# The half blocks of a tile's three products taken behind each other on TensorE

## The edit

TensorE's loop now goes over tiles and no longer over products. In each tile it takes the full blocks of MID, then the half blocks of MID, DOWN and UP, then the full blocks of DOWN, then those of UP. So the half blocks of UP, with their waits for the copy in `sides` and for the rows of the tile before, stand ahead of the full blocks of DOWN, and DOWN is done only after them. The matmul for the means of the next group moves with it, and stands between the full blocks of DOWN and those of UP of the sixth tile. The other engines' programs are as they were.

```diff
-            for m in range(PARTS * CHUNKS):
-                n, part = divmod(m, PARTS)
-                k, r = n // TILES, m % RING
+            for n in range(CHUNKS):
+                mid, down, up = [PARTS * n + part for part in (MID, DOWN, UP)]
                 g, tile = divmod(n, GROUP_CHUNKS)
 
-                if g + 1 < NG and (tile, part) == (GROUP_CHUNKS - 3, UP):
+                if g + 1 < NG and tile == GROUP_CHUNKS - 2:
+                    average_vars(g + 1)
+
+                after(pe, half_ready, n)
+                pe.wait_ge(weights_ready, n // TILES + 1)
+                pe.wait_ge(lo_ready, mid + 1)
+                full_blocks(mid, True, False)
+                half_blocks(mid, False, True).then_inc(part_done, 1)
+                after(pe, rows_ready, SUB * (n - 1) + DOWN)
+                half_blocks(down, True, False)
+                after(pe, rows_ready, SUB * (n - 1) + UP)
+                half_blocks(up, True, False)
+                full_blocks(down, False, True).then_inc(part_done, 1)
+                if g + 1 < NG and tile == GROUP_CHUNKS - 3:
                     average_means(g + 1)
-                if g + 1 < NG and (tile, part) == (GROUP_CHUNKS - 2, MID):
-                    average_vars(g + 1)
-
-                if part == MID:
-                    after(pe, half_ready, n)
-                    pe.wait_ge(weights_ready, k + 1)
-                else:
-                    after(pe, rows_ready, SUB * (n - 1) + part)
-                pe.wait_ge(lo_ready, m + 1)
-                if m % 2 == 0:
-                    full_blocks(m, True, False)
-                    mm = half_blocks(m, False, True)
-                else:
-                    half_blocks(m, True, False)
-                    mm = full_blocks(m, False, True)
-                mm.then_inc(part_done, 1)
+                full_blocks(up, False, True).then_inc(part_done, 1)
```

## The program it belongs to

```python
# x: (8, 8, 1024, 1024) float32; per core (8, 1024, 1024)
def _L0_conv_ref(x, w):                      # w: (8, 1, 13, 13)
    xp = jnp.pad(x, ((0, 0), (0, 0), (6, 6), (6, 6)), mode='reflect')
    return lax.conv_general_dilated(xp, w, window_strides=(1, 1), padding='VALID',
        dimension_numbers=('NCHW', 'OIHW', 'NCHW'), feature_group_count=8)

def _L1_conv_ref(x, weight, bias):           # weight: (8, 8, 3, 3)
    w = binarize(weight)                     # sign(weight) * mean|weight| per output channel
    xp = jnp.pad(x, ((0, 0), (0, 0), (1, 1), (1, 1)), mode='edge')
    return lax.conv_general_dilated(xp, w, window_strides=(1, 1), padding='VALID',
        dimension_numbers=('NCHW', 'OIHW', 'NCHW')) + bias[None, :, None, None]

x = x + _L0_conv_ref(_gn(x), L0_conv_w)      # _gn: 4 groups of 2 channels
x = x + _L1_conv_ref(_gn(x), L1_conv_weight, L1_conv_bias)
```

## The kernel as it stood

| what | value |
|---|---|
| time, median of 3 | 601.43 us |
| span of the profiled execution | 603.2 us (slowest core; all cores 593.1 to 603.2) |
| TensorE (PE) busy | 527.9 us, 88% |
| VectorE (DVE) busy | 504.3 us, 84% |
| ScalarE (ACT) busy | 410.9 us, 68% |
| full blocks, L473 | x1152, idle before them 7.9 us, most of it 5.6 us for the first weights |
| half blocks, L489 and L491 | x288 each, idle before them 3.1 and 0.0 us |

### Profiler output for the unedited kernel

How to read it: one execution, slowest core, us unless ns; L and a number is a source line. 1 busy time by engine, 2 the same in 40 slices (tenths; PEclk the granted TensorE clock), 3 DMA queues, 4 the chain that set the end, 5 groups by cost and what they waited for, 6 DMA issues and landing times.

```text
span 603.2 us, 8078 instructions; the slowest of 8 cores (593.1 to 603.2 us)
## 1 busy us (share of the span) xinstructions
PE 527.9 (88%) x2914; PEld 237.5 (39%) x2914; DVE 504.3 (84%) x584; ACT 410.9 (68%) x453; POOL 130.9 (22%) x69
## 2 busy tenths in 40 slices
PE   0009999999999999999999999489999999998996
PEld 0003343334443434444344443135555555444453
DVE  3779999889999899998889874389888878876894
ACT  0036776787877686877868783399888756767770
POOL 1305234434425243444444310000000000000000
PEclk9999999999999999999999999779999999999999
DMA  8995999999999999985578999999999999999966
GB/s 220 312 260 143 307 269 286 247 267 249 274 223 268 255 251 285 217 225 131 152 176 191 262 241 233 245 290 271 319 335 333 332 329 330 346 334 316 337 223 216
DMA packets 112270, 158.32 MB, mean 262 GB/s; under 512 B 6511, under 2 KB 85231, under 8 KB 112231
## 3 DMA queue, kind: packets, MB, share of 16 engines
q1 hardware_dynamic: 39298, 91.75, 56.0%
q10 hardware_dynamic: 72933, 66.06, 37.5%
HBM read 74.82 MB, written 67.11 MB: 235 GB/s over the span
## 4 chain that ended last, share of the span: by engine, by line
PE 36%; DMA 34%; DVE 18%; SPq 5%; issue 3%; ACT 3%; DVEq 0%; ACTq 0%
PE acc L473 24%; DMA x<-y 13%; PE acc L489 6%; DVE halves L850 6%; DMA mixed<-y 6%; DMA x<-in_xb 5%; DMA y<-yst 4%; DVE xbn L769 3%; PE acc L554 3%; DMA halves_y<-y 3%; DVE yst L863 3%; DMA sides<-halves 3%; SPq L294 2%; DMA mixed<-mixed 2%; SPq L350 2%
## 5 line engine op out<-in xcount | busy, mean ns | idle before, releaser
L473 PE MATMUL acc<-halves,both_weights 128*128 128x512 f16 x1152 | 262.5, 384 | 7.9 <-DVE both_weights L843 5.6
L554 PE MATMUL acc<-x,sign 128*128 128x512 f16 x584 | 177.1, 385 | 13.1 <-ACT x L703 6.6
L473 PEld LDWEIGHTS acc<-halves,both_weights 128*128 128x128 f16 x1152 | 109.0, 98 | 155.9 <-issue 26.9
L850 DVE SCALAR_TENSOR_TENSOR halves<-x,gain,halves 128x1040 f16<-128x1040 f32 x64 | 95.5, 1493 | 16.1 <-ACT halves L601 15.9
L922 DVE TENSOR_TENSOR x<-halves,x 128x2048 f16<-128x2048 f32 (+2 forms) x39 | 83.9, 2153 | 20.6 <-ACT x L682 20.3
L435 POOL TENSOR_TENSOR mixed<-x 128x1040 f32<-128x1040 f32 x32 | 64.6, 2018 | 154.5 <-DVE halves L850 144.5
L863 DVE SCALAR_TENSOR_TENSOR yst<-acc,unscale,halves_y 128x1024 f32<-128x1024 f32 x64 | 81.6, 1277 | 12.8 <-DMA y<-yst 11.7
L769 DVE BATCH_NORM_STATS2 xbn<-x 128x6 f32<-128x508 f32 (+1 forms) x128 | 79.1, 669 | 15.5 <-DMA x<-in_xb 15.2
L618 ACT ACTIVATE square_buf<-yst,unlevel 128x1024 f16<-128x1024 f32 x64 | 72.8, 1137 | 27.5 <-DVE yst L863 27.5
L435 POOL TENSOR_TENSOR x<-x 128x1040 f32<-128x1040 f32 x32 | 65.9, 2060 | 65.0 <-DVE halves L850 56.3
L609 ACT ACTIVATE halves_y<-acc,level,unscale 128x1024 f32<-128x1024 f32 x32 | 38.5, 1203 | 60.4 <-PE acc L491 34.2
(11 more groups left out here) (97 smaller groups left out, 440.0 us busy)
## 6 DMA issues: line engine op xcount, KB each, us to landing
y<-yst ACTq DMA_DIRECT2D x31, 1024.0 KB, 9.6
x<-in_xb SPq DMA_DIRECT2D x56, 520.0 KB, 7.2
y<-yst ACTq DMA_DIRECT2D x21, 896.0 KB, 11.4
x<-y SPq DMA_DIRECT2D x31, 448.0 KB
sides<-halves SPq DMA_DIRECT2D x96, 130.0 KB, 5.7
x<-y SPq DMA_DIRECT2D x18, 512.0 KB, 11.2
y<-spare_out ACTq DMA_DIRECT2D x7, 896.0 KB, 11.8
y<-both_weights ACTq DMA_DIRECT2D x6, 896.0 KB, 10.7
```

Source lines behind the costliest of these rows:

```text
L473: mm = nc.tensor.matmul(sums(part)[:, a:a + 4, :], wt[k % 2][:, w:w + P], part_rows(src[r])[:, a:a + 4, j:j + J_OUT], start=starts and j = ...
L554: mm = nc.tensor.matmul(out, wt, src[:, c0 + tap - 1:c1 + tap - 1, 1:1 + J_OUT], start=first, stop=last)
L850: nc.vector.scalar_tensor_tensor(out=part_rows(lo[m % RING]), in0=part_source(n, part), scalar=gain[g % 2][:], in1=part_rows(hi[m % RING]) ...
```

## Timing with the edit

Run time stayed within half a per cent, up by 0.35%.

The changed kernel takes 603.37 us (median of 22 runs), where the kernel before takes 600.60 us (22 runs beside them). The ratio is 1.0035, 95% interval 1.0018 to 1.0052: slower by about 2 us. Four of the 22 runs of the changed kernel fell into a slower state, and the ratio leaves them out, so it is not the quotient of the medians. The time is that of the slowest core. The span of a core, averaged over all cores and these runs, is 595.5 us, and 594.5 us in 26 runs of the kernel before, so the mean core lost about 1 us.

A forecast was written before the change was run, and what follows sets the result against it. TensorE sets the pace in the first stage (98% busy), VectorE right behind (95%). Net waits of 4.5 us against 3.2 us saved give 601.4 + 1.3 = 602.7 us, range 599.0 to 606.5.

The forecast's parts named there:

- the main mechanism: UP's half blocks need their copy in `sides` 2.7 to 5.3 us earlier; the supply comes no earlier, so TensorE probably waits.
- The net of the waits: First stage, three groups with statistics: a wait of 1 to 3 us per group, about 1.5 us net each, 4.5 us.
- their place: Waits come where VectorE falls behind in tiles with statistics, in three groups of channels; the second stage doesn't change.
- The saving: TensorE's changes between full and half blocks: 48 stretches of half blocks become 32, sixteen less at 0.2 us, 3.2 us.
- The rival: Experiments' rival theory, no chance given: DOWN ends 1.4 us later, and VectorE, the rows and the ring with it.
- The step on the means: At the sixth tile TensorE waited anyway for the means, about 1.3 us, which takes back part of the wait.
- The 13.4 us named as the slowest copy: The copy to `sides` takes 5.7 us in the median and up to 13.4 us.
- the times given for tile 9: Low half starts at 223.89 us, upper half blocks at 234.43; 2.7 us earlier leaves 6.5 us, near the copy's median.

## Looking back

### Why the prediction was right, and where it was not

The forecast was slower by 1.3 us, as the difference of a saving and of larger waits. Measured was slower by 0.35%, about 2.1 us, with medians of 603.37 and 600.60 us. The direction and the main mechanism held. The net of the waits was mis-sized, their place was partly wrong, and two terms of opposite sign, +1.1 and -2.1 us, were left out. That the forecast came as near as it did is partly luck.

**The main cause.** The new order needs the copy of UP's halves 12 to 24 full blocks earlier, and nothing makes it earlier. The waits of TensorE for copies grew from 2.9 to 10.4 us per core, 9.4 of them before UP's half blocks. With UP's lower half blocks reading other rows in place, so without the early wait for the copy but in the same new order and with the copy still made, the kernel took 597.49 us against 600.59 before (ratio 0.9946), where the changed kernel has 1.0035: the wait costs 0.9%, more than the whole loss. With UP's half blocks alone put back behind DOWN's full blocks it took 600.22 us, and the waits for copies were 2.0 us.

**The saving was right.** The prediction had 16 stretches of half blocks less at 0.2 us, 3.2 us (a stretch is a run of half blocks between two of full blocks). In stretches without waits a tile went from 10.09 to 10.00 us, 2.9 us in 32 tiles. The old and the new order, both with UP's lower half blocks reading in place, took 600.74 and 597.49 us, 3.2 us apart (from the intervals an estimate of 1.5 to 5 us). The Trainium skill, TensorEngine Tiling (Array Packing), Key Properties, says that changing the tiling mode drains TensorE while changing the tile within a mode does not. The traces agree in the price, though they do not show a drain as such: about 0.1 us is lost on each side of a stretch of half blocks, and pairs inside one, which change the tile and not the mode, follow each other at 0.21 us.

**The rival fell.** DOWN now ends behind UP's half blocks, and that could slow VectorE, which adds it. The kernel with UP's lower half blocks reading in place keeps that later end and is faster than the kernel before (597.49 us). Something of it is seen: TensorE's waits for the rows that VectorE adds were 0.7 us before (one wait of 5.2 us on one core), 1.9 after, and 4.4 in that kernel, where they are the largest that is left.

**The net of the waits was sized too small.** The prediction took a wait of 1 to 3 us for each of three groups of channels, about 1.3 us of it taken back where TensorE waited anyway for the means of the next group, and from that 1.5 us net each, 4.5 us. The middle of its own range, 2 us, would have left 0.7 us net, 2.1 us in all, and with 3.2 us saved a faster kernel; 4.5 us needs 2.8 us each, and no reason is given for it. Measured: copies +7.5 us, rows +1.2 us, means -2.8 us, together +5.9 us. The step on the means held in kind, as TensorE arrives later there and no longer waits at all, but it gave back 2.8 us where three times 1.3 were counted.

Two of its readings were off without moving the sum. The 13.4 us named as the slowest copy is a load for the second layer at 389 us of the span; the slowest copy of halves on that core took 11.7 us. And the times given for tile 9 are those of the 18th tile.

**Their place was partly wrong.** The prediction tied the waits to VectorE falling behind in tiles with statistics, about equally in the first three of the four groups. Of the 10.4 us, 5.8 lie before 82 us of the span, 4.5 of them in the third tile, where the first copies queue with loads (one took 10.7 us from issue to landing), and 2.4 us in the last group, which has no statistics at all. But the start isn't a cause by itself. With the old order in the first four tiles the kernel still took 603.31 us: waits before 82 us fell to 2.4 us, those behind grew from 4.6 to 7.2 us.

**What the prediction left out.** The granted clock. After a wait of 4.3 us at 77 us of the span it stands at 0.50, that is 1.2 GHz, until 82 us, and the next 36 full blocks take 9.9 us instead of 8.0. Between 46 and 82 us the mean over the cores fell from 0.964 to 0.926, worth about 1.4 us (0.038 of 36 us); over the whole first layer it fell from 0.995 to 0.992, about 1.1 us. Waits, saving and clock make 5.9 - 2.9 + 1.1 = 4.1 us, and from the first to the last block the first layer grew by 4.3 us (338.0 to 342.3). The other term is what follows: from the last block to the first matmul of the second layer the kernel before takes 8.7 us and the changed one 6.6. These 2.1 us come back, and leave the 2.2 us by which the first layer grew (346.7 to 348.9, mean of the cores). Why that stretch is shorter was not tested.

### What to carry to other kernels

A regrouping that saves changes of mode on the busiest engine is paid for in lead: list, for each operand that the moved work needs, how much earlier it is needed, and set that against the time from its making to its landing, with the slowest transfers in view and not the median. Work that was ready (here DOWN's twelve full blocks) should not stand behind work that may wait. And where two engines are both busy over 90% (here 98 and 95% of a stretch), work added to one of them can move the time by much less than itself, as its waits shrink. With every product beginning with its full blocks, 10.3 us more on TensorE cost 2.6 us; with UP's half blocks put back, 3.2 us more than the kernel before cost nothing clear of the noise.

### What the runs showed of the hardware

- Changing between full blocks (128 rows) and half blocks (64 rows) costs about 0.1 us each way: 0.21 us per stretch, from the kernel with 48 more stretches, whose tiles without waits took 10.41 us against 10.09, 10.3 us more in 32 tiles.
- In a wait of 4.3 us at the start of the first layer, from 72.7 to 77.0 us, the clock fell to half. The rows of core 4 after, by stretch (its length, busy time of PE, PEld, DVE, ACT, POOL, then the granted clock, DMA share, GB/s):

```profile
75.00:76.00 1.00, 0.00 (x0) 0.00 (x0) 1.00 (x3) 0.97 (x2) 0.11 (x1) 0.73 1.04 272
76.00:78.00 2.00, 1.02 (x6) 0.33 (x6) 1.21 (x2) 2.00 (x3) 0.64 (x1) 0.50 1.12 363
78.00:80.00 2.00, 2.00 (x7) 0.59 (x5) 0.00 (x0) 0.03 (x1) 1.39 (x1) 0.50 1.03 339
80.00:82.00 2.00, 2.00 (x6) 0.76 (x5) 0.00 (x0) 0.00 (x0) 0.00 (x0) 0.50 1.17 310
82.00:84.00 2.00, 2.00 (x10) 0.85 (x9) 0.83 (x1) 0.82 (x1) 0.00 (x0) 0.93 0.82 232
84.00:86.00 2.00, 2.00 (x11) 0.92 (x10) 1.97 (x5) 1.58 (x3) 0.00 (x0) 1.00 0.09 28
```

  So a wait of this length costs itself and some 2 us more. The many waits under 2 us later in the stage left the clock at 1.00 (mean of the cores from 114 to 384 us).
- A copy of 130 KB from partitions of a core to others, issued by SyncE, landed 2.3 us after its issue at best, 4.6 to 4.8 us in the median of each core of the changed kernel and, with loads of 520 KB on the same queue, up to 12.0 us (core 2, third tile). The Trainium skill, DMA: Bandwidth & Descriptors, Anatomy of one DMA, fits one transfer issued from GpSimd as about 2.0 us fixed plus its bytes over 436 GB/s, an estimate of 2.3 us for this size. The fastest copies, on SyncE's queue, agree with that; the median here is twice as long.
